# Rescheduling one transformer block on eight cores: where router logits, softmax norms, constant-row blocks and staged x tiles are placed

### Which function is being tuned?

```python
xn = layernorm(x)                                   # x: (8, 2048, 1024)
q, k, v = split(einsum('bse,fe->bsf', xn, w_qkv))   # 16 heads of 64
attn = softmax(where(causal, q @ k.T * scale, -1e30))
a = (attn @ v) @ w_out.T

logits = xn @ wr + br                               # 4 experts
topk_vals, topk_idx = top_k(logits, 2)
gates = softmax(topk_vals)
h = gelu(einsum('nd,edh->enh', xn, w1) + b1)        # hidden size 4096
y = einsum('enh,ehd->end', h, w2) + b2
c = einsum('eh,ehd->ed', gelu(b1), w2) + b2         # one constant row per expert
out = sum_k gates * (y_sel - c_sel + c.sum(axis=0))
x = x + a + out
```

### What was edited?

- Logits: the prologue holds 12 of them in place of 20, all behind the sixth pass of nine or later, and those of tile 2 move to the attention steps. The rate of logits per step is 0.92 in the first pair, 0.82 up to the fourth and 0.72 then.
- x tiles 2 and 3 are staged in the space of the second pair's q and k, and the four normalised-row buffers `xnb` take their old place, which is also that of the probabilities. So ACT, not DVE, now waits for the stores of `xnb` before the attention steps.
- The logarithms and exponential of a finished query tile are issued two steps after it and the product three steps after it, each behind the exponential of the next scores, where both followed one step earlier or at once. The larger dose of filling PE work moves from key block 0 to key block 1, and the load of `wo` a query tile further back.
- The constant row's eight `gw` blocks go from `emit_y` of steps 0 to 3 (behind tiles 3 and the last but one) to `emit_h` of steps 1 to 4 (hidden blocks 2 and 13), and use the accumulators of the token tiles. Each load follows its buffer's last use there; POOL waits for that use before it goes on to the w1 loads of the next step.

```diff
@@ -194,7 +194,8 @@
     junk = at("junk", [128, 1024], BF16, o_xg + 16384)
     ohB = at("ohB", [128, 64 * 80], BF16, o_xg)
     ohA = [at(f"ohA{i}", [128, 2048], BF16, o_xg + 10240 + 4096 * i) for i in range(2)]
-    xt_off = [o_wv + 8192 + 4096 * t for t in range(2)] + [o_p + 4096 * t for t in range(6)] + \
+    xt_off = [o_wv + 8192 + 4096 * t for t in range(2)] + [o_qk + 8192 + 4096 * t for t in range(2)] + \
+        [o_p + 4096 * t for t in range(2, 6)] + \
         [o_cat + 4096 * t for t in range(8)]
     xt = [at(f"xt{t}", [128, 2048], F32, xt_off[t]) if t % 2 == 0 else None for t in range(NTS)]
     xr = [at(f"xr{i}", [128, 1024], F32, o) for i, o in
@@ -408,7 +409,7 @@
             pass
 
     def logit(ts, k, half):
-        if (ts, k, half) == (2, 0, 0):
+        if (ts, k, half) == (3, 0, 0):
             W("vector", "SWRB", v_wr)
             W("vector", "SWR", C["SWR"])
             W("vector", "SG", v_c2)
@@ -421,7 +422,7 @@
             accum_out=lraw[:, half * 64 + ts * 4 + k:half * 64 + ts * 4 + k + 1]))
 
 
-    xnb = [at(f"xnb{i}", [128, 1024], BF16, o_qk + 8192 + 2048 * i) for i in range(4)]
+    xnb = [at(f"xnb{i}", [128, 1024], BF16, o_p + 2048 * i) for i in range(4)]
 
     def norm_stats(j):
 
@@ -487,7 +488,7 @@
             xn_ev[ts] = ("SS", I("scalar", "SS", lambda s: s.activation(dst, src, AF.Identity)))
         trg[ts % 2] = xn_ev[ts]
 
-    first_logits = [(ts, k, half) for ts in (2, 3, 8) for k in range(NE) for half in range(2)]
+    first_logits = [(ts, k, half) for ts in (3, 8) for k in range(NE) for half in range(2)]
     v_nm = norm_stats(0)
     for j in range(9):
         if j >= 1:
@@ -500,7 +501,7 @@
                 load_wqk(1)
         if j < 7:
             v_nm = norm_stats(j + 1)
-        for _ in range((0, 0, 0, 3, 4, 4, 4, 4, 1)[j]):
+        for _ in range((0, 0, 0, 0, 0, 3, 3, 3, 3)[j]):
             logit(*first_logits.pop(0))
         if 2 <= j < 8:
             for ts in (2 * j - 4, 2 * j - 3):
@@ -527,7 +528,7 @@
     W("tensor", "SG", v_c2)
     W("vector", "SG", v_c2)
     for b in range(4):
-        W("vector", f"SXN{b}", C[f"SXN{b}"])
+        W("scalar", f"SXN{b}", C[f"SXN{b}"])
 
     def geom(i):
 
@@ -615,9 +616,10 @@
             for h in range(2):
                 last_u[h] = ("SV", I("vector", "SV", lambda v, h=h: v.tensor_copy(
                     u[:, h * 512:(h + 1) * 512], P45[:, h * 512:(h + 1) * 512])))
-            pend.append(lambda: normalise(hp, qt, u, last_u[1]))
-
-    def normalise(hp, qt, u, copied):
+            copied = last_u[1]
+            pend.append((i + 2, lambda: normalise(i + 3, hp, qt, u, copied)))
+
+    def normalise(then, hp, qt, u, copied):
         W("scalar", *copied)
         W("scalar", *u_read[0])
         E("scalar", lambda s: s.activation(rcp[0:64, :], u[64:128, 0:512], AF.Ln))
@@ -635,7 +637,7 @@
                     cat[r, hp * S + qt * 512:hp * S + (qt + 1) * 512],
                     u[r, h * 512:(h + 1) * 512], rcp[r, :], ALU.mult)))
             u_read[0] = v_mult[(hp, qt)]
-        later.append(times)
+        later.append((then, times))
 
     fq = []
     popped = [0]
@@ -654,7 +656,7 @@
     dveq = []
 
     dveq += [lambda a=a: logit(*a) for a in first_logits]
-    for ts in (0, 1, 9, 10, 11, 12, 13, 14, 15, 6, 7, 4, 5):
+    for ts in (2, 0, 1, 9, 10, 11, 12, 13, 14, 15, 6, 7, 4, 5):
         for k in range(NE):
             for half in range(2):
                 dveq.append(lambda ts=ts, k=k, half=half: logit(ts, k, half))
@@ -966,7 +968,7 @@
 
     def cost(i):
         hp, qt, kb, blocks, n = geom(i)
-        return 0.14 + 2 * n * 0.00095 + (2.0 if kb == 0 else 0.0)
+        return 0.14 + 2 * n * 0.00095 + (2.0 if kb == 1 else 0.0)
 
     emit_qk(0)
     emit_qk(1)
@@ -990,27 +992,28 @@
             assert ("k", hp, 3) in done and ("q", hp, 3) in done
             W("gpsimd", "ST", C["ST"])
             load_wqk(hp + 2)
-        if hp == 4 and qt == 0 and kb == 2:
+        if hp == 4 and qt == 1 and kb == 0:
             W("gpsimd", "ST", C["ST"])
-            W("gpsimd", *u_read[0])
+            W("gpsimd", *v_mult[(3, 3)])
             I("gpsimd", "SWO", lambda g: g.dma_start(wo[:], wo_h.ap()), 16)
         if i + 2 < n_st:
             emit_qk(i + 2)
         if i + 1 < n_st:
             emit_exp(i + 1)
-        while later:
-            later.pop(0)()
-        while pend:
-            pend.pop(0)()
+
+        if later and later[0][0] == i:
+            later.pop(0)[1]()
+        if pend and pend[0][0] == i:
+            pend.pop(0)[1]()
         cum += cost(i)
         if hp < NPAIR - 1:
             fill(max(0, int(round(tot * min(1.0, cum / (0.92 * csum_)))) - popped[0]))
         else:
-            fill(3 if kb else 10)
+            fill(10 if kb == 1 else 3)
         if hp == NPAIR - 1 and qt and kb == 3:
             fq.extend(o_group(ts, half) for ts in o_early[qt - 1] for half in range(2))
 
-        dacc += 2.0 if i < 2 else 0.78 if hp < 4 else 1.2
+        dacc += 2.0 if i < 2 else 0.92 if hp == 0 else 0.82 if hp < 4 else 0.72
         while dacc >= 1.0:
             dacc -= 1.0
             if dveq:
@@ -1137,8 +1140,14 @@
                     gel[(step, hc)] = geluv[i]
                 if hc % 4 == 3:
                     hblk[(step, b)] = v_g
-                if first and 1 <= step < 4 and hc == 8:
+                if first and 1 <= step < 5 and hc in (2, 13):
+                    W("tensor", "SGW", state["gwv"])
+                    k = 2 * step - 2 + (hc == 13)
+                    state["gw"] = g_rows([(j, 3 * 32 + k * 4 + j, gw, j * 1024, True, True)
+                                          for j in range(4)], py_next, evict, hc == 13)
                     load_gw()
+                if first and 1 <= step < 5 and hc == 14:
+                    g_sum(NE - 1, C["SV"], py_next, evict)
                 if first and (step, hc) in DENSE:
                     dense()
                 if first and step == 0 and o_late:
@@ -1165,9 +1174,10 @@
             state["a"] += 1
             return i, (P45, P67)[i % 2]
 
-        def g_rows(mms, add=False):
-
-            i, pt = aux_next()
+        def g_rows(mms, nxt=None, ev=None, add=False):
+
+            i, pt = (nxt or aux_next)()
+            ev = auxev if ev is None else ev
             v_g = 0
             for half in range(2):
                 for k, (grp, col, rhs, o, st, sp) in enumerate(mms):
@@ -1182,14 +1192,15 @@
             W("vector", "ST", v_g)
             if add:
                 E("vector", lambda v: v.drain())
-                auxev[i] = I("vector", "SV", lambda v: v.tensor_tensor(gacc[:], pt[:], gacc[:], ALU.add))
+                ev[i] = I("vector", "SV", lambda v: v.tensor_tensor(gacc[:], pt[:], gacc[:], ALU.add))
             else:
-                auxev[i] = I("vector", "SV", lambda v: v.tensor_copy(gacc[:], pt[:]))
+                ev[i] = I("vector", "SV", lambda v: v.tensor_copy(gacc[:], pt[:]))
             return v_g
 
-        def g_sum(e_, v_gacc):
-
-            i, pt = aux_next()
+        def g_sum(e_, v_gacc, nxt=None, ev=None):
+
+            i, pt = (nxt or aux_next)()
+            ev = auxev if ev is None else ev
             W("tensor", "SV", v_gacc)
             v_g = 0
             for half in range(2):
@@ -1201,7 +1212,7 @@
                 W("vector", "SB2", 16)
             state["c"] = 1
             E("vector", lambda v: v.drain())
-            auxev[i] = I("vector", "SV", lambda v: v.tensor_tensor(c8[:], pt[0:8, :], c8[:], ALU.add))
+            ev[i] = I("vector", "SV", lambda v: v.tensor_tensor(c8[:], pt[0:8, :], c8[:], ALU.add))
 
         def o_tile(ts):
 
@@ -1316,15 +1327,8 @@
                     g_rows([(b, e_ * 32 + u * 16 + 4 * b + j, w2b[b], j * 1024, j == 0, j == 3)
                             for j in range(4) for b in range(4)])
                     v_ga = C["SV"]
-                if first and step < 4 and p in (3, last - 1):
-                    W("tensor", "SGW", state["gwv"])
-                    state["gw"] = g_rows([(j, 3 * 32 + (2 * step + (p > 4)) * 4 + j, gw, j * 1024, True, True)
-                                          for j in range(4)], add=(p > 4))
-                    v_ga = C["SV"]
-                    if p == 3:
-                        load_gw()
-                if first and (step < 6 and p == 2 or step < 4 and p == last):
-                    g_sum(e_ if p == 2 else NE - 1, v_ga)
+                if first and step < 6 and p == 2:
+                    g_sum(e_, v_ga)
                 if first and step == 6 and 0 < p < 8:
                     dense(True)
                 if first and step == 7 and p == last:
```

### Where does the old version spend its time?

One profiled execution on the slowest core, in us unless ns is written; L12 is line 12 of the kernel. 1 busy time (PEld: TensorE's weight loads), 2 busy tenths in 40 slices (PEclk: granted clock), 3 DMA queues, 4 the chain that ended last, 5 costly groups with the idle time before them and its releaser, 6 DMA issues.

```text
span 1627.9 us, 21836 instructions; the slowest of 8 cores (1608.9 to 1627.9 us)
## 1 busy us (share of the span) xinstructions
PE 1476.5 (91%) x7600; PEld 655.7 (40%) x7600; DVE 479.2 (29%) x855; ACT 626.0 (38%) x780; POOL 222.3 (14%) x242
## 2 busy tenths in 40 slices
PE   3589889877888899999998999997999999999997
PEld 1233333322322245545643444443644644444443
DVE  4476666676433421121021021021012012013111
ACT  4377888767788752202400301400410410320310
POOL 3011221000011000121022011011120012111112
PEclk9799999988999899999998999998999999999999
DMA  9312000030023776695996944999950986777925
GB/s 255 122 39 53 1 14 14 1 66 1 14 52 66 167 137 178 149 175 96 145 159 100 159 61 100 164 115 95 168 111 1 155 133 83 130 114 104 171 40 79
DMA packets 112890, 162.24 MB, mean 100 GB/s; under 512 B 41844, under 2 KB 74740, under 8 KB 112248
## 3 DMA queue, kind: packets, MB, share of 16 engines
q0 software_dynamic: 67520, 123.74, 47.0%
q1 hardware_dynamic: 45240, 36.79, 11.0%
HBM read 196.17 MB, written 38.80 MB: 144 GB/s over the span
## 4 chain that ended last, share of the span: by engine, by line
PE 60%; issue 12%; PEld 7%; ACT 6%; DMA 5%; DVE 5%; SPq 2%; DVEq 1%; PEldq 1%; POOL 1%; ACTq 0%; POOLq 0%
PE P L1123 22%; PE P L1347 17%; PE P L369 6%; PE P L604 5%; ACT p L577 4%; PE P L560 4%; PEld P L1347 4%; DMA gw<-w 3%; PEld P L1123 3%; PE P L1213 2%; DMA wr_bc<-wrt 2%; PE P L387 2%; DVE usb L616 2%; SPq L257 1%; PE P L902 1%
## 5 line engine op out<-in xcount | busy, mean ns | idle before, releaser
L1123 PE MATMUL P<-xg,w1b 128*128 128x512 bf16 (+2 forms) x2560 | 468.8, 345 | 16.5 <-issue 14.5
L1347 PE MATMUL P<-w2b,h_sb 128*128 128x512 bf16 (+1 forms) x2144 | 458.9, 381 | 0.0
L1134 ACT ACTIVATE h_sb<-P,b_sb 128x512 bf16<-128x512 f32 (+2 forms) x320 | 196.2, 613 | 547.9 <-PE P L1123 547.9
L577 ACT ACTIVATE p<-P,cneg,c 128x1024 bf16<-128x1024 f32 (+1 forms) x288 | 321.7, 1154 | 62.3 <-PE P L560 58.5
L1123 PEld LDWEIGHTS P<-xg,w1b 128*128 128x128 bf16 x2560 | 251.7, 98 | 231.4 <-issue 26.1
L1347 PEld LDWEIGHTS P<-w2b,h_sb 128*128 128x128 bf16 (+1 forms) x2144 | 202.4, 99 | 256.7 <-issue 21.5
L604 PE MATMUL P<-p,v_sb 128*128 128x512 bf16 (+3 forms) x640 | 172.5, 359 | 14.1 <-DVE p L584 8.8
L369 PE MATMUL P<-xn_fm,wp 128*128 128x512 bf16 x512 | 149.1, 399 | 9.2 <-ACT v_sb L398 3.6
L560 PE MATMUL P<-q,k 64*128 64x512 bf16 (+3 forms) x640 | 112.4, 363 | 41.6 <-ACT p L577 38.7
L1366 DVE SCALAR_TENSOR_TENSOR yacc<-P,gate_sb,yacc 128x1024 f32<-128x1024 f32 x31 | 39.8, 1284 | 364.0 <-PE P L1347 358.3
L1363 DVE TENSOR_SCALAR yacc<-P,gate_sb 128x1024 f32<-128x1024 f32 x32 | 41.1, 1284 | 317.7 <-PE P L1347 304.9
(11 more groups left out here) (167 smaller groups left out, 716.3 us busy)
## 6 DMA issues: line engine op xcount, KB each, us to landing
w1b<-w POOLq DMA_DIRECT2D x32, 1024.0 KB, 17.7
w2b<-w POOLq DMA_DIRECT2D x32, 1024.0 KB, 18.2
xt<-x SPq DMA_DIRECT2D x8, 1024.0 KB, 27.3
xr<-x SPq DMA_DIRECT2D x16, 512.0 KB, 4.8
y<-xr SPq DMA_DIRECT2D x16, 512.0 KB, 5.0
gw<-w POOLq DMA_DIRECT2D x8, 1024.0 KB, 25.9
y<-dst POOLq DMA_DIRECT2D x16, 512.0 KB, 6.4
wp<-wqk POOLq DMA_DIRECT2D x8, 512.0 KB, 5.1
```

The lines of the kernel that those rows point to most:

```text
L577: v_exp[i] = I("scalar", "SS", lambda s: s.activation(dst, src, AF.Exp, bias=cneg8[:, 0:1], scale=c0125[:, 0:1]))
L1123: fn = (lambda t, b=b, hc=hc, dc=dc, o=o, n=n, bank=bank: t.matmul(bank[:, 0:n], w1b[b][:, dc * 512 + (hc % 4) * 128:dc * 512 + (hc % 4 + ...
L1134: geluv[i] = I("scalar", "SS", lambda s, hc=hc, o=o, n=n, bank=bank, col=col: s.activation(h_sb[:, hc * PITCH + o:hc * PITCH + o + n], ban ...
L1347: fn = (lambda tt, b=b, k=k, off=off, rows=rows, r=r, half=half, pt=pt: tt.matmul(pt[r:r + rows, half * 512:(half + 1) * 512], h_sb[:, k * ...
```

### How long did it take before?

| quantity | value |
|---|---|
| time, three runs | 1624.34, 1633.66, 5647.57 us (median 1633.66) |
| profiled execution | 1629.43 us |
| its span (slowest core), all cores | 1627.9 us, 1608.9 to 1627.9 us |
| PE busy | 1476.5 us, 91% |
| PEld / ACT / DVE / POOL busy | 655.7 / 626.0 / 479.2 / 222.3 us |
| granted PE clock by core | 0.965 to 0.975 |
| PE busy in 0 to 40 / 40 to 80 us | 11.80 / 23.55 us |
| granted PE clock in 40 to 80 us | 0.78 |
| PE busy in 80 to 600 us | 468.74 of 520 us |
| PE busy in 600 to 1628 us | 992.44 of 1028 us |
| DMA share in 720 to 900 us | 0.84 |

### What happened to the run time?

Faster: a run takes 3.1% less time than it did.

The kernel with the change takes 1585.69 us (median of 4 runs, 1577.02 to 1602.88), the kernel before 1634.82 us (median of 4, one of them 5647.57 us). The ratio is 0.9688 with a 95% interval of 0.9637 to 0.9739: 3.1% faster. The profiled execution took 1577.02 us; its spans over the cores are 1564.1 to 1575.4 us, where before they were 1608.9 to 1627.9 us. Ratios here compare fast executions alone, since in the others the cores of one die are granted a lower clock, whatever the kernel; the profiled execution with norm and dose both put back is of that other kind, so its attention stage is also given for cores 4 to 7, which kept their clock.

A forecast was written before the change was run, and what follows sets the result against it. The prediction took PE to bound the span and summed cuts in its waits, 10 + 8 + 14 = 32 us. From about 1630 us, with a few us given back, this gave 1602 us, range 1582 to 1624 us.

The forecast's parts named there:

- a few us given back: Whole kernel: crowded loads were to return a few us of the gain, giving 1602 us from about 1630 us.
- the three mechanisms: PE's waits for k's eviction (prologue), exponentials (attention) and the constant row's block shrink: 10, 14 and 8 us off.
- The prologue, forecast 10 us: Prologue: of PE's 12.3 us wait for evictions of k, 2 to 3 us stay and 10 come off.
- the clock, which the forecast called a possible extra: Prologue: some more gain may come from the clock, at 0.78 in that stretch; no size given.
- The attention stage, forecast 14 us: Attention: exponentials go before the norm; of PE's 38.7 us of waits for them, 14 come off, bounds 5 to 25.
- The constant row's blocks, forecast 8 us: Experts: PE's 10.7 us wait for the block goes, some may return at block 13; 8 us off.
- the strongest case against: Experts: POOL, held at hidden block 13, issues w1 loads late; four starved steps of 15 us each, about 1660 us.

### Why was the prediction right, and where its terms were off?

The forecast was 1602 us, by a sum of 32 us off and a few us given back, with a range of 1582 to 1624 us; a time within 2% of before was held likelier (0.53) than one faster by more (0.43). It took 1585.69 us against 1634.82 us, ratio 0.9688. The direction and the three mechanisms were right, and the time lies near the range's lower end. The gain, 49.1 us, was larger than the sum, for the reasons below. That the time still lies in the range is in part luck: an attention term sized far too small met a cost that the forecast had not seen.

**The main cause** is that evictions and exponentials no longer stand in an in-order engine's stream behind an instruction that waits. The larger part is the norm of finished query tiles (two logarithms and an exponential on ACT). With it and the larger dose of filling work (projections that PE does between the attention products) put back, attention takes 492.8 us; with the late norm and the old dose it takes 455.4 us, 37.4 us less; with the new dose as well, as in the changed kernel, 468.8 us. The second part is the router logits: with them put back to the fourth pass the prologue takes 92.6 us, with the change 75.2 us.

**The prologue, forecast 10 us, measured 16.6 us (mean of the cores).** The forecast took PE's wait of 12.3 us for the eviction of k, and kept 2 to 3 us of it, for a rest of DVE's wait for the router weights. That deduction was one mis-sized step. DVE still waits about 2 us for the weights after the change, but behind that wait there is no eviction that PE is short of, so PE's wait went to nothing. (Before it was 11.4 to 15.3 us on the 8 cores, 12.9 us in the mean.) Two more terms stood at nothing in the sum. One is the smaller number of logits: with all 20 kept but moved to the sixth pass and later the prologue took 78.1 us, so the place is worth 14.5 us and the number 2.9 us. The other is the clock, which the forecast called a possible extra. Windows of the kernel before (window, length, busy us of PE, PEld, DVE, ACT, POOL with counts, granted clock, DMA share, GB/s) show PE idle and then at half clock, and its timeline shows the same 16 matmuls at either clock:

```profile
47.00:60.00 13.00, 0.75 (x12) 0.52 (x9) 3.34 (x9) 3.28 (x3) 1.08 (x2) 0.64 0.63 225
60.00:63.00 3.00, 3.00 (x8) 1.03 (x7) 3.00 (x6) 0.00 (x0) 0.00 (x0) 0.50 0.00 0
63.00:66.00 3.00, 3.00 (x20) 1.52 (x19) 2.76 (x9) 1.85 (x6) 0.00 (x0) 0.80 0.00 0
66.00:72.00 6.00, 3.92 (x25) 1.77 (x22) 5.74 (x14) 4.26 (x7) 1.08 (x2) 1.00 0.19 74
```

```profile
59.81 5.76 PE L387 MATMUL P<-wv,xn_fm 128*128 128x512 bf16 x16 [12.25 <-DVE k L378]
66.30 3.62 PE L387 MATMUL P<-wv,xn_fm 128*128 128x512 bf16 x16
```

After 12 us of idleness the granted clock stood at 0.50, which is 1.2 GHz, and rose to 1.00, 2.4 GHz, when PE had worked on; the 16 value matmuls right after the wait took 5.76 us, and 16 of the same kind at full clock 3.62 us, so the lower clock cost about 2 us behind this wait. The Trainium skill, page TensorE: Matmul & The Clock Gate, section "What's actually happening", gives the same two levels and says that activity releases the lower one; the trace agrees.

**The attention stage, forecast 14 us with bounds of 5 to 25, measured 27.1 us, above the upper bound.** The mechanism forecast was right: the logarithms on ACT waited for DVE's copy of the sum (48.7 us in all) and the next exponentials stood behind them. With the norm alone put back, ACT again stood 42.1 us and attention rose to 486.6 us. The mis-sized step was to take only 14 us of PE's 38.7 us of waits for exponentials, and nothing for what the waits cost besides. With the dose of filling work where it was, the late norm took those waits from 43.1 to 13.9 us on one core, and PE's busy time over the stage fell by 12.5 us there as its granted clock rose from 0.95 to 0.98. What the forecast did not price at all is the dose: moved from key block 0 to key block 1 it costs 13.4 us once the norm is late. Then only three filling matmuls stand between a tile's last product and the next tile's first, and PE waits for DVE to copy the one accumulator out, 19.1 us in 48 places against 7.5 us in 14 with the dose put back. That is 11.6 us; the wait for exponentials gives 5.6 us back, and PE is busy 7.7 us longer, which is explained only in part (two products held apart take 0.38 us each, together 0.59 us). Beside the early norm the same move gains 6.2 us (492.8 to 486.6 us), since there the wait for exponentials falls by 18.9 us and outweighs the longer wait for the copy. The two terms, not seen apart, made an error in each direction. 3.1 us of the stage (495.9 to 492.8 us) are in none of the parts put back; the rate of the logits and the later load of `wo` were not tried by themselves.

**The constant row's blocks, forecast 8 us, measured 4.4 us for the whole expert stage in the mean.** The forecast read 10.7 us on the slowest core of the kernel before. On the other cores the same wait was 7.6, 6.5 and 0.7 us, and nil on four of them, 3.2 us in the mean. Taken out of each core's span before, these waits would have left another core the slowest, one that had none, at 1623.7 us in place of 1627.9: an estimate of 4.2 us for that execution. So the term was sized by one core, where the next slowest core limits the gain. With the blocks put back alone the wait came back on three cores, on another one the longest (14.0 us), and the mean of the stage rose by 2.9 us; but that stage scatters as much between kernels in which it is the same. What these waits cost the metric, which goes by the slowest core, stays open.

**The few us given back to crowded loads** did not show. In steps 1 to 4 POOL issues the w1 loads only behind hidden block 13, and the w1 loads take 23.5 us from issue to landing (median) where they took 17.7 us; but the products with w2 lie between, and no wait of PE is put down to w1, w2 or `gw` on any of the 8 cores. Its waits without a named releaser are no longer than before either: 10.0 to 16.3 us per core at the hidden products (10.9 to 24.0 before), up to 5.2 us at those with w2 (the same before). So the strongest case against, four starved steps for 1660 us, did not occur.

### What carries over to other kernels?

When an engine that works in order, here DVE or ACT, shows a long wait, look at what stands behind the waiting instruction in its stream, not only at what it computes: here two instructions that nobody was in a hurry for (a router logit, a softmax logarithm) held the evictions and exponentials for which PE waited. And when such an instruction is moved, look again at work that was placed to cover the old wait. The larger dose of filling matmuls, moved one key block later, pays 6.2 us of attention beside the early norm and costs 13.4 us beside the late one: the longer wait for the copy out of a single accumulator, some 12 us, is the same in both, and with the late norm there is little wait for exponentials left to save. Of the kernels tried, attention is fastest with the late norm and the dose where it was (455.4 us).

### What did the runs show of the hardware?

In the kernel before, DVE sat for 17.75 us at one instruction while evictions whose matmuls were done stood behind it. Its timeline, with two more logits between:

```profile
56.59 0.75 DVE L417 SCALAR_TENSOR_TENSOR junk<-xt,mv,wr_bc 128x512 bf16<-128x512 f32 x1 [17.75 <-DMA wr_bc<-wrt]
...
58.77 0.69 DVE L378 CAST k<-P 128x512 bf16<-128x512 f32 x1
```

The eviction of k ran right after the third logit, and PE had been idle since 47.6 us. DVE did not run the evictions ahead of the logit that waited. The Trainium skill, page PSUM — Partial Sum Buffer, section "Engine vs sequencer instructions", says that the queues of ScalarE, VectorE and GpSimdE are strictly first in, first out; the trace agrees.

All eight cores run dense matmuls at the same time and still held a mean granted clock of 0.978 to 0.987 over the whole profiled execution after the change (0.965 to 0.975 before). Part of what the waits of PE cost was paid in a lower clock: over attention, on one core, PE's busy time itself fell from 425.92 us at a clock of 0.95 to 413.40 us at 0.98 when the norm was moved and the dose left. By the trace's clock records the stage had ten stretches at half clock with the norm early, 46.5 us in all, and four with it late, 14.8 us.
